# A fused transformer block: the loading and splitting of the first x chunk and of the QKV weights, reordered

### What does this kernel compute?

```python
def _L0_attn_ref(x, w_qkv, b_qkv, w_o, b_o):      # x: 2 x 2048 x 1024 float32
    qkv = x @ w_qkv.T + b_qkv                     # w_qkv: 1536 x 1024 (32 q, 8 k, 8 v heads of 32)
    q, k, v = jnp.split(qkv, [q_dim, q_dim + kv_dim], axis=-1)
    ...
    q = apply_rope(q, 0)
    k = apply_rope(k, 0)
    ...
    return out @ w_o.T + b_o

x = _layernorm(x + _L0_attn_ref(x, w_qkv, b_qkv, w_o, b_o))
x = _layernorm(x + _L0_ffn_ref(x, up, down, perm))
```

### Which lines change?

The first chunk of x is loaded and split in four pieces, two behind each of the first two weight pieces, and TensorE's first product waits for each piece as it comes to it. The biases and the tables of the first chunk are loaded behind these. Weight pieces 0 to 3 are split ahead of the loop; pieces 4 to 11 are split two at a time ahead of the rotations 0 to 3, on ScalarE as on VectorE. The loads of pieces 2 to 9 are issued ahead of the second chunk of x, and those of pieces 10 and 11 behind the first store.

```diff
--- before.py
+++ after.py
@@ -47,6 +47,7 @@
 LOWEST = -3.0e38
 FH, FD, FM = 16, 64, 256
 DMA = 16
+FIRST_PIECES = 4
 
 
 def ds(start, size):
@@ -94,6 +95,7 @@
         w_loaded = [sem(f"w_loaded{i}") for i in range(2)]
         w_hi_done = sem("w_hi_done")
         w_split = sem("w_split")
+        first_x = [sem(f"first_x{i}") for i in range(FIRST_PIECES)]
         x_loaded = sem("x_loaded")
         x_hi_done = sem("x_hi_done")
         x_split = sem("x_split")
@@ -110,6 +112,14 @@
         block = ctx.enter_context(nc.Block())
         ITER = NCH // 2
 
+        def first_piece(tile, i):
+
+            return tile[:, i * KT // FIRST_PIECES:(i + 1) * KT // FIRST_PIECES, :]
+
+        def pieces_to(c):
+
+            return FIRST_PIECES + c
+
         def rows_of(n):
 
             return slice(n % 2 * (KT // 2), (n % 2 + 1) * (KT // 2))
@@ -122,22 +132,33 @@
             def load_x(c):
                 sp.dma_start(x_in[:, :, :], x_chunks[ds(c, 1)].rearrange("c (k p) t -> p (c k) t", p=P)).then_inc(x_loaded, DMA)
 
-            sp.dma_start(bqk[:, :], bias_qk).then_inc(bias_in, DMA)
-            sp.dma_start(bv[:, :], bias_v.rearrange("(a n) -> a n", a=1).to_broadcast([P, NKV])).then_inc(bias_in, DMA)
-            load_x(0)
-            for n in range(2 * NB):
+            def load_w(n):
                 if n >= 2:
                     sp.wait_ge(w_split, n - 1)
                 sp.dma_start(w_in[:, n % 2, :, :], wqkvT[rows_of(n % 2).start * P:rows_of(n % 2).stop * P, cols_of(n)]
                              .rearrange("(k p) n -> p k n", p=P)).then_inc(w_loaded[n % 2], DMA)
+
+            def load_first(i):
+                rows = slice(i * D // FIRST_PIECES, (i + 1) * D // FIRST_PIECES)
+                sp.dma_start(first_piece(x_in, i), x_chunks[0, rows, :].rearrange("(k p) t -> p k t", p=P)).then_inc(first_x[i], DMA)
+
             sp.sem_inc(qk_stored, 4 * DMA)
             for i in range(2):
                 sp.sem_inc(v_stored[i], DMA)
+            for half in range(2):
+                load_w(half)
+                for i in range(half * FIRST_PIECES // 2, (half + 1) * FIRST_PIECES // 2):
+                    load_first(i)
+            sp.dma_start(bqk[:, :], bias_qk).then_inc(bias_in, DMA)
+            sp.dma_start(bv[:, :], bias_v.rearrange("(a n) -> a n", a=1).to_broadcast([P, NKV])).then_inc(bias_in, DMA)
+            sp.dma_start(trig[:, 0, :], cos[:, 0:CH]).then_inc(trig_loaded, DMA)
+            sp.dma_start(trig[:, 1, :], sin[:, 0:CH]).then_inc(trig_loaded, DMA)
+            for n in range(2, 2 * NB - 2):
+                load_w(n)
 
             def load_trig(c):
                 tok = (c % CPB) * CH
-                if c:
-                    sp.wait_ge(rope_mul, c * QK_PAIRS + 2)
+                sp.wait_ge(rope_mul, c * QK_PAIRS + 2)
                 sp.dma_start(trig[:, 0, :], cos[:, ds(tok, CH)]).then_inc(trig_loaded, DMA)
                 sp.dma_start(trig[:, 1, :], sin[:, ds(tok, CH)]).then_inc(trig_loaded, DMA)
 
@@ -155,25 +176,27 @@
                              .rearrange("b g p k d -> p (b g) (k d)"),
                              v_out[:, t % 2, :].rearrange("p (g d) -> p g d", d=HD)).then_inc(v_stored[t % 2], DMA)
 
-            load_trig(0)
-            sp.wait_ge(x_split, 1)
+            sp.wait_ge(x_split, pieces_to(0))
             load_x(1)
             for c in range(NCH):
                 for j in range(QK_PAIRS - 1):
                     store_qk(c, j)
+                    if c == 0 and j == 0:
+                        load_w(2 * NB - 2)
+                        load_w(2 * NB - 1)
                 if c + 1 < NCH:
                     load_trig(c + 1)
                 for t in range(CH // P):
                     store_v(c, t)
                 store_qk(c, QK_PAIRS - 1)
                 if c + 2 < NCH:
-                    sp.wait_ge(x_split, c + 2)
+                    sp.wait_ge(x_split, pieces_to(c + 1))
                     load_x(c + 2)
 
             sp.wait_ge(qk_stored, 4 * DMA * (NCH * QK_PAIRS + 1))
             for i in range(2):
                 sp.wait_ge(v_stored[i], DMA * (NCH * 2 + 1))
-            sp.wait_ge(x_loaded, DMA * NCH)
+            sp.wait_ge(x_loaded, DMA * (NCH - 1))
 
         @block.scalar
         def _(act):
@@ -182,21 +205,28 @@
                 act.activation(w_hi[:, rows_of(n), cols_of(n)], w_in[:, n % 2, :, :], ACT.Copy).then_inc(w_hi_done, 1)
 
             def split_x(c, u):
-                act.wait_ge(x_loaded, (c + 1) * DMA)
+                act.wait_ge(x_loaded, c * DMA)
                 act.wait_ge(v_ready, c * 2)
                 act.activation(x_hi[:, u, :, :], x_in[:, :, :], ACT.Copy).then_inc(x_hi_done, 1)
 
-            split_w(0)
-            split_w(1)
-            act.wait_ge(x_loaded, DMA)
-            act.activation(x_hi[:, 0, :, :], x_in[:, :, :], ACT.Copy).then_inc(x_hi_done, 1)
-            for n in range(2, 2 * NB):
-                split_w(n)
+            def split_first(i):
+                act.wait_ge(first_x[i], DMA)
+                act.activation(first_piece(x_hi[:, 0, :, :], i), first_piece(x_in, i), ACT.Copy).then_inc(x_hi_done, 1)
+
+            for half in range(2):
+                split_w(half)
+                for i in range(half * FIRST_PIECES // 2, (half + 1) * FIRST_PIECES // 2):
+                    split_first(i)
+            split_w(2)
+            split_w(3)
             for it in range(ITER):
                 for u in range(2):
                     c = it * 2 + u
                     for j in range(QK_PAIRS):
                         n = c * QK_PAIRS + j
+                        if n < NB - 2:
+                            split_w(2 * n + 4)
+                            split_w(2 * n + 5)
                         if j == 2 and c + 1 < NCH:
                             split_x(c + 1, 1 - u)
                         act.wait_ge(rope_sum, 2 * n + 2)
@@ -227,20 +257,29 @@
                                   ALU.subtract).then_inc(w_split, 1)
 
             def split_x(c, u):
-                dve.wait_ge(x_hi_done, c + 1)
+                dve.wait_ge(x_hi_done, pieces_to(c))
                 dve.tensor_tensor(x_lo[:, u, :, :], x_in[:, :, :], x_hi[:, u, :, :].bitcast(F32), ALU.subtract).then_inc(x_split, 1)
 
-            split_w(0)
-            split_w(1)
-            split_x(0, 0)
-            for n in range(2, 2 * NB):
-                split_w(n)
+            def split_first(i):
+                dve.wait_ge(x_hi_done, i + 1)
+                dve.tensor_tensor(first_piece(x_lo[:, 0, :, :], i), first_piece(x_in, i), first_piece(x_hi[:, 0, :, :], i).bitcast(F32),
+                                  ALU.subtract).then_inc(x_split, 1)
+
+            for half in range(2):
+                split_w(half)
+                for i in range(half * FIRST_PIECES // 2, (half + 1) * FIRST_PIECES // 2):
+                    split_first(i)
+            split_w(2)
+            split_w(3)
             dve.wait_ge(bias_in, 2 * DMA)
             for it in range(ITER):
                 for u in range(2):
                     c = it * 2 + u
                     for j in range(QK_PAIRS):
                         n = c * QK_PAIRS + j
+                        if n < NB - 2:
+                            split_w(2 * n + 4)
+                            split_w(2 * n + 5)
                         if j == 3 and c + 1 < NCH:
                             split_x(c + 1, 1 - u)
                         if j == 0:
@@ -266,15 +305,20 @@
             for it in range(ITER):
                 for u in range(2):
                     c = it * 2 + u
-                    pe.wait_ge(x_split, c + 1)
+                    if c:
+                        pe.wait_ge(x_split, pieces_to(c))
                     for j in range(QK_PAIRS):
                         n = c * QK_PAIRS + j
-                        pe.wait_ge(w_split, 2 * (j + 1))
+                        if n:
+                            pe.wait_ge(w_split, 2 * (j + 1))
                         pe.wait_ge(rope_mul, n + 1)
                         for part in range(2):
                             cols = slice((2 * j + part) * P, (2 * j + part + 1) * P)
                             terms = [(w, x, k) for k in range(KT) for w, x in ((w_hi, x_hi), (w_hi, x_lo), (w_lo, x_hi))]
                             for i, (w, x, k) in enumerate(terms):
+                                if n == 0 and part == 0 and i % 3 == 0:
+                                    pe.wait_ge(w_split, k // (KT // 2) + 1)
+                                    pe.wait_ge(x_split, k * FIRST_PIECES // KT + 1)
                                 ins = pe.matmul(ps_qk[:, j % 2 if u == 0 else (j + QK_PAIRS) % 2, part, :], w[:, k, cols], x[:, u, k, :],
                                                 start=(i == 0), stop=(i == len(terms) - 1))
                         ins.then_inc(qk_ready, 1)
```

### What does the profiler show before the change?

The page is one execution under the profiler, slowest core; times in us unless marked ns, Lnnn a source line. Parts: engine busy times, 40 slices in busy tenths (PEclk is TensorE's granted clock), DMA queues, the critical chain, the costliest instruction groups (busy, mean ns, idle before and its releaser), DMA issues. The chain is left out here.

```text
span 3565.6 us, 50576 instructions
## 1 busy us (share of the span) xinstructions
PE 3347.2 (94%) x18588; PEld 1944.4 (55%) x18588; DVE 2086.2 (59%) x4451; ACT 1651.5 (46%) x3086; POOL 2116.2 (59%) x1523
## 2 busy tenths in 40 slices
PE   6999997999999999999999999999999899969775
PEld 5888885544444444444444444444443688844332
DVE  3223225766666666666666666666663456645554
ACT  2111110565555655565565556556566112217653
POOL 2444342566676666766766766766677455524775
PEclk9999996999999999999999999999999899989887
DMA  4443435010110110110110110110200443422221
GB/s 150 132 140 118 136 108 154 25 49 25 49 49 25 49 49 25 49 49 26 49 49 25 52 45 25 58 40 25 58 19 19 144 146 130 137 110 80 95 95 71
DMA packets 157783, 256.60 MB, mean 72 GB/s; under 512 B 45824, under 2 KB 54272, under 8 KB 155744
## 3 DMA queue, kind: packets, MB, share of 16 engines
q1 hardware_dynamic: 145888, 215.61, 19.6%
q0 software_dynamic: 11648, 37.76, 3.2%
HBM read 153.70 MB, written 98.57 MB: 71 GB/s over the span
## 5 line engine op out<-in xcount | busy, mean ns | idle before, releaser
L579 ACT ACTIVATE probs<-ps_s 128x512 f32<-128x512 f32 (+3 forms) x2560 | 1211.8, 541 | 793.5 <-PE ps_s L729 685.7
L638 POOL TENSOR_TENSOR pairs<-probs 128x1024 f32<-128x1024 f32 (+2 forms) x640 | 1228.7, 1940 | 499.0 <-ACT probs L579 499.0
L665 DVE TENSOR_REDUCE part_max<-ps_m 128x1 f32<-128x512 f32 x1536 | 971.7, 684 | 345.5 <-PE ps_m L719 343.6
L729 PE MATMUL ps_s<-q_st,k_st 98*128 98x512 f32 (+3 forms) x2560 | 992.8, 400 | 7.9 <-ACT probs L579 6.2
L719 PE MATMUL ps_m<-k_st,q_st 96*128 96x512 f32 (+3 forms) x2560 | 958.8, 397 | 38.3 <-DMA ident<-identity 21.8
L729 PEld LDWEIGHTS ps_s<-q_st,k_st 98*128 98x128 f32 x2560 | 480.6, 189 | 562.0 <-ACT probs L579 264.4
L661 DVE CUSTOM_DVE_ANT_0 scratch<-ps_m,causal 128x128 f32<-128x128 f32 (+3 forms) x1024 | 463.5, 487 | 300.4 <-PE ps_m L719 292.1
L719 PEld LDWEIGHTS ps_m<-k_st,q_st 96*128 96x128 f32 x2560 | 489.6, 193 | 243.7 <-DVE part_max L665 130.7
L740 PE MATMUL ps_o<-probs,v_st 128*32 128x512 f32 (+3 forms) x5120 | 600.9, 541 | 0.5 <-POOL probs L622 0.5
L751 PE MATMUL ps_l<-pairs,ones 128*32 128x512 f32 (+1 forms) x2560 | 306.4, 550 | 0.9 <-POOL pairs L638 0.9
L251 DVE SCALAR_TENSOR_TENSOR prod<-ps_qk,bqk,trig 128x512 f32<-128x512 f32 x160 | 109.1, 745 | 294.4 <-POOL halves L217 161.9
(11 more groups left out here) (97 smaller groups left out, 3335.5 us busy)
## 6 DMA issues: line engine op xcount, KB each, us to landing
qk_halves<-halves SPq DMA_DIRECT2D x160, 256.0 KB
q_st<-qk_halves SPq DMA_DIRECT2D x64, 512.0 KB, 4.7
x_in<-x_chunks SPq DMA_DIRECT2D x8, 2048.0 KB, 12.0
q_st<-qk_halves SPq DMA_DIRECT2D x64, 256.0 KB, 3.4
att_o<-o_sb SPq DMA_DIRECT2D x64, 256.0 KB, 2.4
x<-z SPq DMA_DIRECT2D x32, 512.0 KB, 5.6
x<-x SPq DMA_DIRECT2D x32, 512.0 KB, 6.9
att<-att_o SPq DMA_DIRECT2D x7, 2048.0 KB, 8.3
```

What stands on the lines that cost most here:

```text
L579: act.activation(probs[:, x % RING, j, off:CH], ps_s[:, n % SB, off:CH], ACT.Exp, scale=HD ** -0.5).then_inc(exp_done, 1)
L638: pool.tensor_tensor(pairs[:, x // 2 % 2, heads, off:CH], probs[:, (x - 1) % RING, heads, off:CH], probs[:, x % RING, heads, off:CH], ALU. ...
L665: dve.tensor_reduce(part_max[:, j, t, g:g + 1], ps_m[:, bank, 0:w], AX.X, ALU.max).then_inc(m_used, 1)
L729: pe.matmul(ps_s[:, n % SB, off:CH], k_st[0:ROWS + 2, p % 2, kt * P:(kt + 1) * P], q_st[0:ROWS + 2, c, j, off:CH], start=True, stop=True). ...
```

### What were the times without the change?

| what | value |
|---|---|
| time, median of 3 runs | 3563.59 us (3563.58 to 3564.04) |
| the profiled execution, its own time | 3567.31 us |
| its span in the profile | 3565.6 us |
| PE, PEld busy in the span | 3347.2 us (94%), 1944.4 us (55%) |
| DVE, ACT, POOL busy in the span | 2086.2 us (59%), 1651.5 us (46%), 2116.2 us (59%) |
| L278, the q and k products, 3 x 640 matmuls | 251.3 + 250.8 + 250.5 us busy |

### Faster or slower?

Change in run time: -0.43%.

The changed kernel takes 3550.43 us (median of 6 runs, 3547.20 to 3554.41) against 3564.68 us for the kernel before in the same comparison (6 runs, 3563.58 to 3570.66). The ratio is 0.9957, 95% interval 0.9944 to 0.9970: faster by 0.43%, 14.2 us. The forecast was 3549 us with a range of 3540 to 3556. The profiled execution took 3547.20 us and is the fastest of the six; its span is 3545.5 us.

The account below looks back on a forecast made before the run. The prediction took TensorE to bound this stage once it runs, losing time in the first chunk only. Its terms, 12 + 8.4 - 6.5, gave about 14 us gained, so 3549 us, range 3540 to 3556.

Parts of the forecast that it names:

- The start: First chunk: TensorE has half the first pair nearly done by about 16 us, not begun at 24.0 us before; 12 us gained.
- The wait for the first rotation: First chunk: first rotation at about 28 us instead of 52.3 us, so 6.8 us wait and 1.6 us of low clock go.
- The first store behind the second x chunk: First chunk: store queues behind two weight pieces and 2 MB of x, delaying ScalarE's second and the third rotation; 5 us lost.
- The last weight pieces: First chunk: 1 to 2 us lost for pieces 10 and 11 together with the clock.
- The later chunks and stages untouched: After the first chunk: the change neither gains nor loses time in later chunks and stages.
- The strongest opposite case: First chunk: store, weight splits and rotations delay each other 6 us in each of four pairs; with low clock, all given back, 3568 us.

### Why was the prediction right?

The main cause: with x in four pieces between the first weight pieces, TensorE starts at 8.7 us instead of 24.0 us, and with the weight splits dealt between the rotations (a rotation is the multiplication of a pair's result by the tables and what follows it up to the store), its 6.8 us wait before the third pair of the first chunk disappears. A new wait of 8.7 us before the fifth pair takes part of that back. TensorE comes to the first chunk's v products at 77.8 us instead of 90.1 us, keeps those 12.3 us to the end of the projection, and the kernel takes 3550.43 us instead of 3564.68 us. Both parts carry it: with the splits undealt and x in pieces the v products start at 82.9 us (7.2 us gained), with the splits dealt and x whole at 84.9 us (5.2 us gained). The last figure isn't the dealing's alone: that kernel still loads the first two weight pieces ahead of x and starts TensorE at 20.6 us, 3.4 us before the kernel before. With all else as in the change, dealing the splits is worth 5.1 us (82.9 to 77.8 us) and cutting x 7.1 us (84.9 to 77.8 us).

Step by step:

- **The start, forecast as 12 us gained, measured 15.5 us.** The forecast had half of the first pair nearly done by 16 us, and it was: the 24th of its 48 matmuls starts at 16.22 us. What it sized too small is what the kernel before spends on that half. Its 12 us are the 8 us from 16 to 24 us and so about 4 us for the work, but the 24th matmul of the kernel before starts at 31.71 us, 7.7 us behind the first, as that kernel too has a slow opening. So this term was 3.5 us too small. The pieces hardly paced TensorE: it waited 0.24 us for one of them.

  Matmuls of the opening and the 24th one, first of the kernel before, then of the changed one:

```profile
28.04 0.63 PE L278 MATMUL ps_qk<-x_hi,w_hi 128*128 128x512 f32 x1
28.46 0.63 PE L278 MATMUL ps_qk<-x_lo,w_hi 128*128 128x512 f32 x1
...
31.71 0.39 PE L278 MATMUL ps_qk<-x_hi,w_lo 128*128 128x512 f32 x1
```

```profile
11.44 0.63 PE L322 MATMUL ps_qk<-x_hi,w_hi 128*128 128x512 f32 x1
11.87 0.58 PE L322 MATMUL ps_qk<-x_lo,w_hi 128*128 128x512 f32 x1
...
16.22 0.39 PE L322 MATMUL ps_qk<-x_hi,w_lo 128*128 128x512 f32 x1
```

  The spacing in that opening is 0.43 us a matmul, against 0.23 us behind it; it lasts until 28.9 us in the kernel before and until 12.3 us, three matmuls less, in the changed one. The Trainium skill, "TensorE: Matmul & The Clock Gate", section "Wait — 56ns, not 53.3ns?", gives 426.7 ns from start to start for 512 columns at 1.2 GHz, and the section "What's actually happening" says that the default state is throttled. The matmuls of both traces agree with it, though the PEclk column prints 1.00 there.
- **The wait for the first rotation, forecast as 6.8 us plus 1.6 us of low clock, all gained.** The 6.8 us went, as the first rotation started at 27.6 us instead of 52.3 us, long before the third pair wanted it. The low clock wasn't gained: it came back behind the new wait (granted 0.56 over the 4 us that followed, 10 matmuls, where 4 us at a granted clock of 1.00 behind the shorter wait told below hold 18). The forecast did count 1 to 2 us for this on the other side, together with the last weight pieces.
- **The first store behind the second x chunk, forecast as 5 us lost, measured 8.7 us.** The mechanism was the forecast's. ScalarE waited 19.0 us for the store buffer, against 11.1 us in the kernel before. The forecast had the third rotation done at 61 us and TensorE wanting it at 56 us; the trace has 63.4 and 54.7 us. Moving only the store ahead of the load made the wait 2.4 us and brought the v products to 71.6 us and the time to 3544.07 us, a ratio of 0.9934 to the kernel before, where the change itself has 0.9957. That experiment shows the cause. Splitting weight pieces 8 and 9 earlier on ScalarE removed 1.9 us of the 8.7 us and left the store where it was. With the store ahead the last 2.4 us hang on the same chain: VectorE splits pieces 8 and 9 from 50.68 us and is done with the third multiplication at 57.0 us. Whether both orders together remove them no run shows.

  The Trainium skill, "DMA: Bandwidth & Descriptors", section "Queues, rings and completion order", says that each DMA engine consumes the descriptors of a ring in ring order. The two orders of one store and one load agree with that: issued at 39.7 us behind the load the store released ScalarE at 54.9 us, issued at 39.1 us ahead of it at 48.6 us.
- **The last weight pieces, forecast within 1 to 2 us together with the clock.** The wait for piece 11 before the v products was 1.6 us. Its load is issued behind the first store and its split comes behind ScalarE's third rotation. With the split of pieces 8 and 9 moved up this wait disappeared.
- **The later chunks and stages untouched.** The gain is 12.3 us at the first v products and 12.2 us at the last. What the two profiled spans differ by beyond that, 7.9 us, is hardly the change: in the four other variants of it, which start the attention stage between 566.0 and 580.3 us, the part from there to the end takes 2978.3 to 2979.9 us, in the kernel before 2980.4 us, and in the profiled execution of the changed kernel 2972.8 us. That one execution was quick in its later stages, and its mean granted clock was the highest of the six profiled, 0.971 against 0.965 to 0.969; what made it so no run shows.

The sum was 12 + 8.4 - 6.5, about 14 us. From the traces it is 15.5 for the start, plus 6.8 for the old wait, less 8.7 and 1.6 for the new ones: 12.0 us, with the low clock on both sides, against 12.3 us at the v products. The mechanism was right, but that the total came within 2 us is partly luck: the gain at the start was sized 3.5 us too small, and the losses, 10.3 us of waits and nearly 2 us of low clock against a forecast of 6.5 us, were sized too small as well.

The strongest opposite case, in which store, splits and rotations hold each other up by 6 us in each of four pairs, happened in one pair only, with the 1.6 us before the v products as its tail. VectorE is done with the fourth multiplication at 84.7 us, and TensorE, busy with the v products, comes to the second chunk's first pair, which needs the place in PSUM that this frees, at 89.4 us: there the chain was ahead again. The 3568 us put on that case are the 20 us gained less 24 us of holding up; the low clock after each, 1.6 us four times, was named but not counted, and with it the case stands at about 3574 us.

### What carries over to other kernels?

Here a first chunk cut into pieces paid, as TensorE waited for the whole of it, but the next stop in line had to be moved too: the early start, with the weights still split ahead of the first rotation, kept 7.2 us of 15.3 us. Look at what each new order puts in front of small transfers that somebody waits for: a 1 MB store behind a 2 MB load that TensorE did not need yet cost 6 us, and swapping the two brought them back with nothing else changed. And judge such a change by a mark right behind the place where it acts, such as the first start of a later product, since here the spans of two profiled executions differ by 8 us more than the projection shows.

### What did the runs show of the hardware?

With the first store ahead of the second x chunk, TensorE waited 2.4 us before the fifth pair, and the granted clock stayed at full speed: 18 matmuls ran in the next 4 us. In that same trace it waited 3.3 us before the v products, and the clock stayed at 1.00 behind this wait too. With the splits dealt and x in one piece it waited 3.7 us before the fifth pair, and the next 4 us have a granted clock of 0.58 and 11 matmuls. After the waits of 6.8 us (the kernel before), 8.7 us (the changed one) and 15.1 us (x in pieces, splits undealt) it was 0.50, 0.56 and 0.56, with 10 matmuls each, so for part of that time at the lower of the two levels, 1.2 GHz, and not at 2.4 GHz. So the two shorter waits cost little beyond what they last, and the four longer ones an estimated 1.5 to 2 us more (7 or 8 matmuls fewer than 18, at 0.22 us each). Each is one trace.

The wait of 2.4 us (2 matmuls left in it) and the 4 us behind it, then the 4 us behind the wait of 3.3 us (products of 256 columns):

```profile
54.80:57.20 2.40, 0.03 (x2) 0.04 (x1) 2.24 (x4) 2.27 (x1) 0.08 (x1) 1.00 0.87 273
57.20:61.20 4.00, 4.00 (x18) 3.33 (x19) 0.00 (x0) 1.35 (x1) 2.46 (x2) 1.00 0.65 221
...
71.60:75.60 4.00, 3.98 (x33) 3.98 (x34) 4.00 (x1) 0.00 (x0) 0.00 (x0) 1.00 0.50 177
```

The 4 us behind the waits of 3.7, 6.8 and 15.1 us, each from its own trace:

```profile
70.80:74.80 4.00, 4.00 (x11) 3.19 (x12) 0.00 (x0) 0.00 (x0) 2.43 (x2) 0.58 0.66 236
```

```profile
55.20:59.20 4.00, 4.00 (x10) 3.13 (x11) 0.00 (x0) 1.06 (x1) 2.83 (x3) 0.50 0.38 147
```

```profile
48.50:52.50 4.00, 3.95 (x10) 3.18 (x11) 0.00 (x0) 1.06 (x1) 2.83 (x3) 0.56 0.07 25
```
